# Four short per-block operations moved off GpSimd: epsilon to VectorE, experts' numbers and places to ScalarE

**Profiler page.** How to read it: one execution, slowest core, us unless ns; L and a number is a source line. 1 busy time by engine, 2 the same in 40 slices (tenths; PEclk the granted TensorE clock), 3 DMA queues, 4 the chain that set the end, 5 groups by cost and what they waited for, 6 DMA issues and landing times.

```text
span 583.4 us, 13182 instructions
## 1 busy us (share of the span) xinstructions
PE 564.9 (97%) x3980; PEld 445.5 (76%) x3980; DVE 352.9 (61%) x1153; ACT 248.6 (43%) x627; POOL 314.8 (54%) x531
## 2 busy tenths in 40 slices
PE   7999999999999898999999999999999999999997
PEld 7999999999997564658777778777888886456554
DVE  4557677767766646413454654555555555299984
ACT  4555544545554212014555557655555652000110
POOL 3113888888888888840455656555565557200000
PEclk9999999999999979999999999999999999989999
DMA  6974765565543682234555555555565533598833
GB/s 200 284 260 136 244 222 183 170 212 180 166 156 140 165 239 94 93 100 107 134 178 154 165 163 161 163 153 164 157 176 165 157 123 108 213 377 318 304 146 129
DMA packets 65907, 104.35 MB, mean 179 GB/s; under 512 B 9808, under 2 KB 52816, under 8 KB 65744
## 3 DMA queue, kind: packets, MB, share of 16 engines
q1 hardware_dynamic: 48112, 63.62, 37.3%
q0 software_dynamic: 12672, 35.14, 16.4%
q10 hardware_dynamic: 5056, 4.75, 2.6%
HBM read 59.84 MB, written 43.65 MB: 177 GB/s over the span
## 4 chain that ended last, share of the span: by engine, by line
PE 60%; POOL 19%; issue 10%; DVE 4%; DMA 3%; SPq 2%; ACT 1%; POOLq 0%; ACTq 0%; DVEq 0%
PE bank L671 13%; POOL sent L433 12%; PE bank L885 11%; PE bank L693 8%; PE bank L912 8%; PE bank L857 5%; PE bank L881 4%; PE bank L895 2%; PE bank L664 2%; PE bank L909 2%; DMA resid<-x 2%; POOL returned L477 2%; SPq L330 2%; POOL h_rstd L405 1%; PE bank L923 1%
## 5 line engine op out<-in xcount | busy, mean ns | idle before, releaser
L477 POOL DMA_INDIRECT returned<-arena,back x136 | 132.2, 972 | 114.0 <-DVE arena L1281 56.7
L433 POOL DMA_INDIRECT sent<-rows,slot x128 | 128.5, 1004 | 23.5 <-issue 18.7
L671 PE MATMUL bank<-hnt,ws_gu 128*128 128x512 f32 x256 | 116.4, 604 | 1.0 <-DVE slot_prod L1099 1.0
L671 PEld LDWEIGHTS bank<-hnt,ws_gu 128*128 128x128 f32 x256 | 49.1, 194 | 54.7 <-issue 52.3
L885 PE MATMUL bank<-w_gu,arena 128*128 x416 | 79.1, 327 | 0.4 <-ACT arena L567 0.4
L885 PEld LDWEIGHTS bank<-w_gu,arena 128*128 128x128 f32 x416 | 66.0, 190 | 0.7 <-issue 0.6
L567 ACT COPY arena<-bank 128x512 f32<-128x512 f32 x68 | 39.3, 580 | 62.4 <-PE bank L857 62.3
L1281 DVE TENSOR_TENSOR arena<-bank,arena 128x192 f32<-128x192 f32 x68 | 24.1, 355 | 68.5 <-ACT arena L573 68.3
L496 ACT ACTIVATE act_t<-bank 128x512 f32<-128x512 f32 x28 | 16.7, 597 | 111.2 <-PE bank L671 111.2
L1399 DVE SCALAR_TENSOR_TENSOR resid<-arena,combine,resid 128x256 f32<-128x256 f32 x128 | 51.5, 475 | 8.4 <-DMA arena<-returned 8.4
L595 ACT COPY hnt<-w_gu 128x384 f32 x128 | 56.0, 512 | 0.0
(11 more groups left out here) (178 smaller groups left out, 953.3 us busy)
## 6 DMA issues: line engine op xcount, KB each, us to landing
arena<-returned SPq DMA_DIRECT2D x16, 1024.0 KB, 5.7
rows<-sent SPq DMA_DIRECT2D x104, 132.0 KB, 2.3
w_gu<-w_gate_up SPq DMA_DIRECT2D x16, 384.0 KB, 4.9
sent<-rows SPq DMA_DIRECT2D x1, 4224.0 KB, 15.8
rows<-sent SPq DMA_DIRECT2D x128, 33.0 KB
resid<-x SPq DMA_DIRECT2D x16, 256.0 KB, 5.2
att_plain<-ctx_t SPq DMA_DIRECT2D x16, 256.0 KB
att_plain<-ctx SPq DMA_DIRECT2D x16, 256.0 KB, 3.1
```

The costliest lines, as they stand in the source:

```text
L433: pool.indirect_dma_start(out=sent, out_offset=bass.IndirectOffsetOnAxis(ap=slot[:, 2 * b + j, k:k + 1], axis=0), in_=rows[:, u, j, :], in ...
L477: pool.indirect_dma_start(out=returned, out_offset=bass.IndirectOffsetOnAxis(ap=back[:, t:t + 1], axis=0), in_=down_e[u][:, s, :], in_offs ...
L671: last = pe.matmul(bank[:, :], ws_gu[:, c, at:at + P], hnt[:, c, 512 * g:512 * g + 512], start=(c == 0), stop=(c == DC - 1))
```

**Old kernel.**

| | before |
|---|---|
| median of 3 runs | 583.5 us (582.8 to 583.76) |
| the profiled execution's own time | 585.09 us |
| its span | 583.4 us |
| PE busy | 564.9 us (97%) |
| DVE busy | 352.9 us (61%) |
| POOL busy | 314.8 us (54%) |
| ACT busy | 248.6 us (43%) |
| chain that ended last | PE 60%, POOL 19%, issue 10%, DVE 4%, DMA 3% |

**Task.**

```python
x = x + xattn(layernorm(x), ctx, ctx, wq, wk, wv, wo)      # 64 sequences of 64 tokens, 64 + 64 keys
h = layernorm(x)
# layernorm: (x - mean) / sqrt(var + 1e-5)
logits = h @ router_weight.T                                # 32 experts
topv, topi = top_k(softmax(logits), 4); topv /= sum(topv)
out = sum over the 4 experts of topv * (silu(h @ w_gate[e]) * (h @ w_up[e])) @ w_down[e]
shared = (silu(h @ sw_gate) * (h @ sw_up)) @ sw_down
x = x + out + sigmoid(h @ sgate_w) * shared
```

**Modification.** DVE adds epsilon to the variance (`add_eps`), and GpSimd keeps only the power. `number` and `name` run on ACT, one after the other, between the copy of q and the copy of `ot_hi`; they have a semaphore each. ACT's loop gets one more step for the last block. The addition of one is done by ACT's Identity with a bias of ones, which DVE sets at the start.

```diff
@@ gpsimd
-            def inverse_root(b, mo, mo_sem, var, var_sem, rs, rs_sem):
-                wait(pool, mo_sem, b + 1)
-                pool.tensor_scalar(var[:, :], mo[:, :, 1], EPS, None, ALU.add).then_inc(S[var_sem], 1)
+            def inverse_root(b, var, var_sem, rs, rs_sem):
                 wait(pool, var_sem, b + 1)
                 pool.tensor_tensor(rs[:, :], var[:, :], neg_half[:, :], ALU.pow) \
                     .then_inc(S[rs_sem], 1)
-
-            def name(b):
-                wait(pool, "top_idx_ready", b + 1)
-                pool.tensor_scalar(rows[:, b % RING, :, D:D + TOP],
-                                   top_idx[b % 2][:, :, 0:TOP].bitcast(I32), 1.0, None, ALU.add) \
-                    .then_inc(S["named_ready"], 1)
-
-            def number(b):
-                wait(pool, "hn_ready", b + 1)
-                pool.tensor_copy(rows[:, b % RING, :, D + TOP:ROW], place_no[:, 2 * b:2 * b + 2, :]) \
-                    .then_inc(S["named_ready"], 1)
...
-                wait(pool, "named_ready", 2 * b + 2)
+                wait(pool, "numbered", b + 1)
+                wait(pool, "named_ready", b + 1)
                 wait(pool, "slot_ready", b + 1)
...
-                    if turn == 1 and there(n - 3):
-                        number(n - 3)
...
-                    if turn == 4 and there(n - 3):
-                        name(n - 3)
@@ scalar
+            def number(b):
+                wait(act, "hn_ready", b + 1)
+                act.copy(rows[:, b % RING, :, D + TOP:ROW], place_no[:, 2 * b:2 * b + 2, :]) \
+                    .then_inc(S["numbered"], 1)
+
+            def name(b):
+                wait(act, "top_idx_ready", b + 1)
+                act.activation(rows[:, b % RING, :, D:D + TOP], top_idx[b % 2][:, :, 0:TOP].bitcast(I32),
+                               ACT.Identity, bias=one[:, :]).then_inc(S["named_ready"], 1)
+
-            for n in range(-1, blocks + 2):
+            for n in range(-1, blocks + 3):
...
                     act.activation(qt.rearrange("p c t -> p (c t)"), b_q[:, :], ACT.Copy, scale=SCALE) \
                         .then_inc(S["qt_ready"], 1)
-                if n >= blocks - 1:
+                if there(n - 3):
+                    number(n - 3)
+                    name(n - 3)
+                if blocks - 1 <= n < blocks + 2:
                     shared_silu(0, n - (blocks - 1))
@@ vector
+            dve.memset(one[:, :], 1.0).then_inc(S["dve_consts"], 1)
...
+            def add_eps(b, mo, mo_sem, var, var_sem):
+                wait(dve, mo_sem, b + 1)
+                dve.tensor_scalar(var[:, :], mo[:, :, 1], EPS, None, ALU.add).then_inc(S[var_sem], 1)
...
-                    wait(dve, "named_ready", 2 * (b - 1))
+                    wait(dve, "named_ready", b - 1)
...     (after the first of the two sums into `taken`)
+                if there(n + 2):
+                    add_eps(n + 2, moments, "x_moments", var_eps, "x_var")
...     (at the end of the step, after the largest logits)
+                if there(n - 1):
+                    add_eps(n - 1, h_moments, "h_moments_s", h_var_eps, "h_var_s")
```

More of the change, by code:

```diff
@@ L150, in build_xattn_moe @@
         neg_half = sb("neg_half", [P, 2])
+        one = sb("one", [P, 1])
         first_exp = sb("first_exp", [P, 1])
@@ L217, in build_xattn_moe @@
             "h_stats_s", "h_moments_s", "h_var_s", "h_rstd_s", "hn_ready", "hnt_psum", "hnt_ready",
-            "logits_psum", "logits_ready", "named_ready", "breath", "top_val_ready", "top_idx_ready",
+            "logits_psum", "logits_ready", "numbered", "named_ready", "breath", "top_val_ready", "top_idx_ready",
             "onehot_ready", "chosen_ready", "taken_ready", "pos_psum", "pos_read", "slot_ready",
@@ L240, in build_xattn_moe @@
         WARMING_ON = 3
-        DVE_CONSTS = 2
+        DVE_CONSTS = 3
         MARK = {"diffs": 1, "padded": 8, "from": 31, "gate_den": 35}
@@ L455, in _ @@
                             breathe(1)
-                    if turn == 1 and there(n - 3):
-                        number(n - 3)
                     if turn == 2 and there(n + 2):
-                        inverse_root(n + 2, moments, "x_moments", var_eps, "x_var", rstd, "x_rstd")
-                    if turn == 4 and there(n - 3):
-                        name(n - 3)
+                        inverse_root(n + 2, var_eps, "x_var", rstd, "x_rstd")
                 if there(n - 1):
-                    inverse_root(n - 1, h_moments, "h_moments_s", h_var_eps, "h_var_s", h_rstd,
-                                 "h_rstd_s")
+                    inverse_root(n - 1, h_var_eps, "h_var_s", h_rstd, "h_rstd_s")
             while sent_now[0] < len(sends):
```

**Estimate beforehand.** The prediction took TensorE, in a loop through DVE and ACT with next to no slack, to bound the attention phase. It summed 583.5 + 3.4 (blocks) + 0.4 (last steps) - 1.5 (end of phase) = 585.8 us, range 581.5 to 589.5.

**Outcome.** Run time stayed within half a per cent, up by 0.5%.

The changed kernel took 586.59 us (median of 10 runs, 585.64 to 588.31) against 583.78 us for the kernel before in the same comparison (median of 10, 582.8 to 584.92). The ratio is 1.005 with a 95% interval of 1.0037 to 1.0063: slower by about 2.8 us. The profiled execution took 585.66 us over a span of 583.9 us.

A forecast was written before the change was run, and what follows sets the result against it.

The forecast's parts named there:

- That TensorE sets the pace of the attention phase: Attention phase: TensorE almost never idles, 11.35 us a block; the loop through scores, maxima, exponentials and ACT's copy has next to no slack.
- That GpSimd, though it waited for nothing in the steady phase, was not worth relieving there: Attention phase, steady blocks: GpSimd is as full as TensorE, but TensorE never waits for it; relief pays at the phase's end.
- The cost by block: Each attention block: ACT's two operations and DVE's addition, less slack, add some 0.28 us, over 12 blocks 3.4 us.
- the term for ACT: Directly ahead of ACT's copy for the output projection: two short operations at 0.15 us each, 0.3 us a block.
- the slack that was taken off: On the attention loop: 0.1 us of slack a block, set against the added ACT and DVE work.
- DVE's addition ahead of the maxima: On DVE in each attention block: one addition ahead of the next maxima costs about 0.08 us, an estimate.
- What comes back at the end: End of the attention phase: relieving GpSimd shortens waits for the reciprocal root and last normalized rows, returning about 1.5 us.
- The 0.4 us more in the last steps: Last steps of the attention phase: the change costs 0.4 us beyond the 3.4 us over 12 blocks.
- The way to the other side: Attention phase: ACT operations vanish in slack at well under 0.1 us each, last steps gain 2 us: 581.5 us; faster 0.31.

**Why the prediction was right.**

**The main cause.** Two ACT operations of 0.20 and 0.30 us were placed directly ahead of the copy of the attention output's high part, which TensorE needs for its next matmuls. They put that copy off by 0.44 us a block, and the block's period went from 11.38 to 11.81 us, 5.2 us over twelve steps; 1.1 us came back at the end of the phase. With these operations alone the kernel took 586.6 us (ratio 1.0036), with epsilon's addition alone 582.52 us (0.9978), and with the whole change but the two operations moved into ACT's idle gap 582.12 us (0.9961). The whole change measured 1.005. So it is the place, and neither the work nor the engine, that made it slower. The forecast time, 585.8 us, came within 0.8 us of the 586.59 measured; the direction was reasoned, but that closeness is partly luck, since the loss over the twelve steps was put 1.8 us too low, and 0.4 us in the last steps that never came, a stretch ahead of the twelve steps that was 0.60 us shorter, and the clock made up for most of it.

**That TensorE sets the pace of the attention phase, over a loop through DVE and ACT with next to no slack: right, but read from weak rows.** It was read from a wait of 0.31 us for that copy in one block and 0.15 us between the copy's end and its use in another. The first was the exception: between 60 and 170 us it was TensorE's only recorded wait for that copy. The second is no slack: 0.14 or 0.15 us lie between the copy's end and TensorE's start before the change and after it alike, also where TensorE waited for it: 0.31 us before the change (116.56 to 116.71), 0.49 us after it (118.79 to 118.93) and 0.30 us with one of the two operations ahead of the copy (117.92 to 118.06). After the change TensorE waited 0.49 us for it. With the two operations out of the loop the chain of waits from 115 to 129 us is TensorE alone, and the period is 11.40 us. The Trainium skill, Perfetto Trace Analysis, section Optimization Strategies (under Optimizing DMA Performance), advises to optimize the engines that block the critical path when the matmul engine idles for them; here that engine was ACT and not GpSimd, the one that looked full.

**That GpSimd, though it waited for nothing in the steady phase, was not worth relieving there: right.** The chain that ended last ran through GpSimd from 58 to 201 us before the change and gave it 19% of the span. Taking 18.9 us of work off it brought no shorter block: with all four operations off it and ACT's two in the gap the median step was 11.42 us against 11.35. The chain is followed back from the last reciprocal root, and GpSimd worked on without a wait ahead of it, so the chain stays on it; TensorE in the same stretch was 11.39 us busy in a block of 11.41.

**The cost by block, put at 0.28 us: right in kind, too small.** The forecast was 0.30 us for the two ACT operations and 0.08 for DVE's addition, less 0.1 of slack. By the median steps the two operations alone cost 11.77 - 11.35 = 0.42 us, the addition alone 11.43 - 11.35 = 0.08, and both together 0.48. So the term for ACT was too small, and the slack that was taken off was not there: one block before the change in which ACT began 0.28 us late took 0.29 us longer. By the means over twelve steps the whole costs 0.43 us, since two steps before the change were long already. The copy itself was put off by 0.44 us: 0.10 for the copy of the places and 0.20 for the experts' numbers, by the distance from each start to the next, and 0.14 because the first of them started 0.63 us after the copy of q began, where the next large copy had started 0.49 us after it. The Trainium skill, ScalarE: Activation LUTs, section What ACT_TABLE_LOAD costs, gives 186 ns and 0.833 ns an element for an activation with immediate operands, 93 ns more for a pointer operand such as the bias of ones, and an overlap of about 93 ns between neighbours. The trace comes close to it: 198 ns and 298 ns on average for 8 elements, where these figures give 193 and 286, and overlaps of 0.10 us. With only the copy of the places on the loop the period was 11.63 us.

**DVE's addition ahead of the maxima, put at 0.08 us: right.** With epsilon's addition alone on DVE the median step was 11.43 us against 11.35. With the whole change the maxima start 126.33 - 122.94 = 3.39 us after the transposes, against 124.03 - 120.71 = 3.32 before.

**What comes back at the end, put at 1.5 us: 1.1.** The stretch from the last full step to the shared product became 1.65 us shorter, but 0.54 us of that is TensorE's clock, which in the profile before had fallen to 1.2 GHz at 204.5 us. TensorE's matmuls had waited 0.89 us for the last rows (the 1.7 us in the rows read beforehand was the wait of the weight load), and DVE could not normalize these before GpSimd, busy with a send, had made the reciprocal root. Each half of the change alone brought the same stretch down to 28.06 us; the second two operations taken off GpSimd bring nothing more there.

**The 0.4 us more in the last steps: wrong.** There ACT waits for TensorE between its copies, and the two operations fall into those waits: the stretch behind the last full step was 28.06 us with them ahead of the copy and 204.38 - 176.32 = 28.06 us with them behind it. So the sum of 3.4 + 0.4 - 1.5 = 2.3 us was 5.2 - 1.1 = 4.1 us by the terms of the trace, 3.5 us with the stretch ahead of the twelve steps, 0.60 us shorter in that execution, and 2.8 us by the medians.

**The way to the other side**, that the operations pipeline away at well under 0.1 us each, did not come: the shorter one cost 0.10 us of ACT and 0.24 us of delay with the lost overlap. Its time, 581.5 us, is about what the kernel takes once the operations stand in the gap (582.12 us).

**What the clock adds.** The medians and the traces differ by up to 2 us, and the granted clock of the single runs explains most of that. A stretch at 1.2 GHz lowers the mean clock of a run. The 30 runs of the kernel before had means of 0.990 to 0.994, those of the changed kernel 0.994 and 0.997. Within the kernel before, the runs at 0.991 took 585.3 us and those at 0.994 584.09 us, 1.2 us less. So runs of equal clock are compared here, those at 0.994. Beside them stands what the traces give, as the start of the last shared product against 205.78 us before (206.32 less the 0.54 us of the clock).

| kernel | median at clock 0.994 | against before | by the traces |
|---|---|---|---|
| before | 584.09 us (13 runs) | | |
| the whole change | 587.49 us (5 runs) | +3.4 us | +3.5 us |
| only the two ACT operations | 586.88 us (5 runs) | +2.8 us | +3.3 us |
| only epsilon's addition on DVE | 583.86 us (2 runs) | -0.2 us | +0.3 us |
| both ACT operations in the gap | 582.52 us (2 runs) | -1.6 us | -1.4 us |
| one of them in the gap | 585.54 us (3 runs) | +1.5 us | +1.7 us |

The columns agree within about 0.6 us. So the kernel before is about 3.4 us faster than the changed one at equal clock, and the medians show only 2.8 us, which fits runs of the kernel before that held more of the low clock. The changed kernel's runs come from a comparison of their own, in which the clocks of the kernel before are not on record.

**Still open.** Why the kernels with some work off GpSimd ran with less of the low clock is not shown. It fits that TensorE's wait of 0.89 us at the end of the phase is gone, but no run changed that wait alone.

**What to carry to other kernels.**

- When work is moved to an engine with idle time, put it into the idle gap and not merely on the engine. ACT was 43% busy and had 2.55 us of idle time a block, yet with two operations of 0.5 us together a block took 11.81 us in one place and 11.40 in the other; between the two places lie three large copies.
- A chain of waits that runs through an engine which never pauses does not prove that the engine sets the pace. Look at what the busiest engine waits for in one steady block: TensorE's waits told more than GpSimd's 19% of the chain. Look at several blocks: the 0.31 us that it waited for ACT in the block read first came in that block alone.
- Measure the period over many blocks from one instruction that recurs. It showed 0.08 us a block, which medians that move by over 1 us with the clock can't. Take the single steps as well as their mean, since two long steps in twelve raised the mean before the change by about 0.05 us.
- A gap of constant size between the end of one operation and the start of the next is no slack. Compare it with the same gap in a block where the second one is known to wait: 0.15 us in both here.

**What the runs showed of the hardware.**

- A short ACT operation behind a copy of 512 elements costs more delay than its own length less the overlap: in the steady phase the 0.20 us copy alone put the next copy off by 0.24 us, since it started 0.63 us after the start of the 0.60 us copy, and the next large copy had started after 0.49. In the last steps, where the same short copy followed another large one in the kernel with both operations in the gap, it started after 0.48 us. What decides that was not tried.
- The granted clock fell to 1.2 GHz in different places. Before the change it fell at 204.5 us, after TensorE had waited 0.89 and 0.68 us for its operands. With only the two ACT operations moved it fell at about 209.4 us, after waits of 0.68 and 0.51 us. With the whole change it did not fall there after the same two waits (1.00 from 206 to 218 us). With both operations in the gap it fell at about 224.8 us, behind a wait of 1.89 us, and 16 matmuls of the shared product took 9.82 us instead of 7.13.
- A second fall came between 510 and 514 us, behind a wait for `act_t`, in the profiles of four of the six kernels, and not in the two fastest, though TensorE waited as long there. With a wait of 2.70 us (the whole change, first row) the 16 matmuls took 5.35 us, and with 2.85 us (epsilon's addition alone, second row) 3.72 us:

```profile
512.39 5.35 PE L690 MATMUL bank<-ws_d,act_t 128*128 128x256 f32 x16 [2.70 <-DVE act_t L1004]
509.58 3.72 PE L690 MATMUL bank<-ws_d,act_t 128*128 128x256 f32 x16 [2.85 <-DVE act_t L1003]
```

- Such a fall lengthens the matmuls under it by 1.6 to 2.7 us, as much as the change itself, so the spans of two single profiles can't rank these kernels.
